# Tokenizer of a five-stage model: fp32 spread by row tiles, two-chunk sums and an unrolled schedule of four pairs in place of the bf16 split

### Which function is being tuned?

```python
x = features.reshape(b, c, h, s, w, s)                     # 64 images, 64 channels, 64 x 64 pixels, s = 4
reduce_feats = x.mean((3, 5)).reshape(b, c, hw).transpose(0, 2, 1)
unf = x.transpose(0, 1, 2, 4, 3, 5).reshape(b, c, hw, n).transpose(0, 2, 3, 1)
q = _ln(reduce_feats, ln_q_w, ln_q_b) @ Wq.T
q = q.reshape(b, hw, num_heads, d).transpose(0, 2, 1, 3)
kv = _ln(unf, ln_kv_w, ln_kv_b) @ Wkv.T
kv = kv.reshape(b, hw, n, 2, num_heads, d).transpose(3, 0, 4, 1, 2, 5)
k, v = (kv[0], kv[1])
attn = softmax(einsum('bhpd,bhpnd->bhpn', q * scale, k), axis=-1)   # 8 heads, 16 pixels of a patch
aggre = einsum('bhpn,bhpnd->bhpd', attn, v)
aggre = aggre.transpose(0, 2, 1, 3).reshape(b, hw, c)
return reduce_feats + aggre @ proj_w.T + proj_b
```

### Which lines change?

The spread is done in fp32 straight from the weights tile: each chunk's matmul takes the 32 partitions that hold its weights as a row tile of the array and writes 128 rows; two are issued one behind the other, into two banks. The three bf16 parts, their stacking and all that belongs to them go. The sums over pixels take two chunks at a time. The subtraction of the maximum moves from VectorE to GpSimd. Keys are now computed for pair n+2 and statistics for pair n+3 while pair n has its values done; key and value projections alternate chunk by chunk. The input comes in quarters of a pair. The loop is written out for all 32 pairs.

```diff
                 head_sel[lo:lo + HD, a, row] = 1.0
-                for part in range(PARTS):
-                    spread[32 * part + row, a, lo:lo + HD] = 1.0
+                near = C * img + HD * h
+                for g in range(P // 32):
+                    spread[32 * g + row, a, near:near + HD] = 1.0
...
+    NPC = 4
+    PC = PIX // NPC
+    NW = 4
+    NZ = 4
...
+    qsq = sb("tok_qsq", TOK)[:, :]
+    qr = sb("tok_qr", TOK)[:, :]
+    qn = qa = qr
...
+    rstd = sb("tok_rstd", 4 * CH)
...
+    wide = sb("tok_wide", NW * CH)
+    zp = sb("tok_zp", NZ * CH)
+    z = sb("tok_z", 2 * TOK)
...
+    KEY, VALUE, WIDE = (0, 1), (2, 3), (4, 5)
+    STAT, SCORE = 6, 7
...
+        def load(m, q):
+            at = (m % NX) * PIX + q * PC
+            sp.dma_start(xt[:, at:at + PC], x[m][:, q * PC:(q + 1) * PC]).then_inc(x_in[m % NX][q], 16)
+
+        for m in range(NX):
+            for q in range(NPC):
+                load(m, q)
+        for n in range(NP - NX):
+            for q in range(NPC):
+                need(sp, "vx", n * NCH + (q + 1) * (NCH // NPC))
+                load(n + NX, q)
 
...
+        def shift(m):
+            need(pool, "top", m + 1)
+            nc.gpsimd.tensor_tensor(patches(score[:, :]), patches(score[:, :]), over_pixels(top[:, :], CP), ALU.subtract)\
+                .then_inc(S["shifted"], 1)
+
+        def scale(m):
+            need(pool, "exp", m + 1)
+            need(pool, "rstd", m + 1)
+            need(pool, "wide_mm", m * NCH)
+            nc.gpsimd.tensor_tensor(attn[:, :], score[:, :], ring(rstd, m, 4), ALU.mult).then_inc(S["er"], 1)
+
+        for n in range(-3, NP):
+            if ok(n + 3):
+                halves(n + 3, 0)
+                halves(n + 3, 1)
+                quarters(n + 3)
+            if ok(n + 1):
+                shift(n + 1)
+            if ok(n + 3):
+                eighths(n + 3)
+                pools(n + 3)
+            if ok(n + 1):
+                scale(n + 1)
 
...
+        def project_pixels(n, c):
+
+            m, k = (n + 2, c - 1) if c else (n + 1, NCH - 1)
+            if ok(m):
+                need(pe, "kq", m * NCH + k - 1)
+            if ok(n):
+                need(pe, "zmul", n * NCH + c - 1)
+            if ok(m):
+                for half_ in range(CH // N4):
+                    at = (m % NX) * PIX + k * CH + half_ * N4
+                    key = mm(ps[:, KEY[k % 2], half_ * N4:(half_ + 1) * N4], wkc[:, :], by_patch(xt[:, at:at + N4]))
+            if ok(n):
+                for half_ in range(CH // N4):
+                    at = (n % NX) * PIX + c * CH + half_ * N4
+                    val = mm(ps[:, VALUE[c % 2], half_ * N4:(half_ + 1) * N4], wvc[:, :], by_patch(xt[:, at:at + N4]))
+            if ok(m):
+                key.then_inc(S["kx"], 1)
+            if ok(n):
+                val.then_inc(S["vx"], 1)
...
+        def score_mm(m, part):
+            need(pe, "kq", m * NCH + NG * part + NG)
+            if part == 0:
+                need(pe, "s1", m)
+                need(pe, "tok", m - 2)
+            groups(SCORE, K("head_sel"), kq, NG * part).then_inc(S["scored" if part else "score_a"], 1)
+
+        def spread_mm(m, j):
+            need(pe, "attn", m + 1)
+            need(pe, "wide", m * NCH + 2 * j)
+            for u in range(2):
+                c = 2 * j + u
+                g, a = c % NG, c // NG
+                mm(ps[:, WIDE[u], :], K("spread")[32 * g:32 * g + 32, a * P:(a + 1) * P], attn[32 * g:32 * g + 32, :])\
+                    .then_inc(S["wide_mm"], 1)
+
...
+        def project(m):
+            need(pe, "zred", m * (NCH // 2) + NCH // 2)
+            need(pe, "s1", min(m + 3, NP))
...
+            for c in range(NCH):
+                if ok(n) or ok(n + 2) or (c == 0 and ok(n + 1)):
+                    project_pixels(n, c)
+                if c == 0:
+                    if ok(n + 2):
+                        query(n + 2)
+                    if ok(n):
+                        spread_mm(n, 1)
+                if c == 1 and ok(n + 1):
+                    score_mm(n + 1, 1)
+                if c == 2:
+                    if ok(n + 3):
+                        mean_mm(n + 3)
+                    if ok(n):
+                        spread_mm(n, 2)
+                if c == 3:
+                    if ok(n + 3):
+                        var_mm(n + 3, 0)
+                    if ok(n - 1):
                         project(n - 1)
-                    if c >= LAG:
-                        value(n, s, c - LAG)
-                score_mm(n + 1, 4)
-            else:
-                project(n - 1)
-                for c in range(NCH - LAG):
-                    value(n, s, c)
-            for c in range(LAG):
-                value(n, s, NCH - LAG + c)
-                if ahead > 1:
-                    ahead_of(n + 2, (s + 2) % NX, i * 16 + 16 * ((s + 2) // NX + 1), c)
-
-        steps(pe, step)
-        project(NP - 1)
+                if c == 4:
+                    if ok(n + 3):
+                        var_mm(n + 3, 1)
+                    if ok(n):
+                        spread_mm(n, 3)
+                if c == 5 and ok(n + 3):
+                    query_centre(n + 3)
+                if c == 6:
+                    if ok(n + 2):
+                        score_mm(n + 2, 0)
+                    if ok(n + 3):
+                        query_var(n + 3)
...
+        def spread_weights(m, c):
+            need(act, "wide_mm", m * NCH + c + 1)
+            need(act, "zmul", m * NCH + c + 1 - NW)
+            A(ring(wide, c, NW), ps[:, WIDE[c % 2], :], ACT.Copy).then_inc(S["wide"], 1)
...
+
+        for n in range(-3, NP):
+            if ok(n + 2):
+                query_affine(n + 2)
+                query_scale(n + 2)
+            if ok(n):
+                spread_weights(n, 2)
+                spread_weights(n, 3)
+            if ok(n + 3):
+                for q in range(NPC):
+                    squares(n + 3, q)
+                mean_squared(n + 3)
+            if ok(n):
+                spread_weights(n, 4)
+                spread_weights(n, 5)
+            if ok(n + 1):
+                exp_pair(n + 1)
+            if ok(n):
+                base_of(n)
+                spread_weights(n, 6)
+                spread_weights(n, 7)
+            if ok(n + 3):
+                rstd_of(n + 3)
+                query_square(n + 3)
+                query_rstd(n + 3)
+            if ok(n + 1):
+                spread_weights(n + 1, 0)
+                spread_weights(n + 1, 1)
 
     @block.vector
...
+        def value(m, c):
+            need(dve, "vx", m * NCH + c + 1)
+            need(dve, "wide", m * NCH + c + 1)
+            need(dve, "zred", (m * NCH + c + 2 - NZ) // 2)
+            V.tensor_tensor(ring(zp, c, NZ), ps[:, VALUE[c % 2], :], ring(wide, c, NW), ALU.mult).then_inc(S["zmul"], 1)
+
+        def reduce(m, j):
+            need(dve, "zmul", m * NCH + 2 * j + 2)
+            if j == 0:
+                need(dve, "pj", m - 1)
+            at = (m % 2) * TOK + 2 * j * CP
+            lo = (2 * j) % NZ * CH
+            V.tensor_reduce(z[:, at:at + 2 * CP], patches(zp[:, lo:lo + 2 * CH]), AX.X, ALU.add).then_inc(S["zred"], 1)
...
-            for c in range(LAG):
-                if ahead > 0:
-                    softmax(n + 1, (s + 1) % NX, c)
-                value(n, NCH - LAG + c)
-                if ahead > 1:
-                    ahead_of(n + 2, (s + 2) % NX, c)
-            if ahead > 0:
-                softmax(n + 1, (s + 1) % NX, LAG)
...
-
-        steps(dve, step)
-        token(NP - 1, NP // NX - 1, NX - 1)
+                if c == 0 and ok(n - 1):
+                    reduce(n - 1, 3)
+                if c == 5 and ok(n + 3):
+                    variance(n + 3)
+                if c == 7 and ok(n + 3):
+                    query_norm(n + 3)
+                if ok(n):
+                    value(n, c)
+                if c == 0 and ok(n + 1):
+                    key(n + 1, NCH - 1)
+                if c and ok(n + 2):
+                    key(n + 2, c - 1)
+                if c == 2 and ok(n + 1):
+                    scaled(n + 1)
+                if c == 3:
+                    if ok(n):
+                        reduce(n, 0)
+                    if ok(n + 1):
+                        best(n + 1)
+                if c == 4:
+                    if ok(n - 1):
+                        token(n - 1)
+                    if ok(n):
+                        reduce(n, 1)
+                if c == 5 and ok(n + 1):
+                    denominator(n + 1)
+                    inverse(n + 1)
+                if c == 6:
+                    if ok(n + 1):
+                        weight(n + 1)
+                    if ok(n):
+                        reduce(n, 2)
```

More of the change, by code:

```diff
@@ L216, in tokenizer @@
     eighth = half[:, 0:PIX // 8]
-    pooled = sb("tok_pooled", 2 * TOK)
+    pooled = sb("tok_pooled", 4 * TOK)
     base = sb("tok_base", 2 * TOK)
```

(269 more changed lines are left out.)

167 lines of the change are left out of this document (28 added, 139 removed).

### What did one profiled run look like?

One profiled execution on the slowest core, in us unless ns is written; L12 is line 12 of the kernel. 1 busy time (PEld: TensorE's weight loads), 2 busy tenths in 40 slices (PEclk: granted clock), 3 DMA queues, 4 the chain that ended last, 5 costly groups with the idle time before them and its releaser, 6 DMA issues. The chain is left out here.

```text
span 2639.9 us, 36892 instructions
## 1 busy us (share of the span) xinstructions
PE 2246.3 (85%) x10552; PEld 1174.2 (44%) x10552; DVE 1998.7 (76%) x4174; ACT 1576.0 (60%) x2986; POOL 811.0 (31%) x580
## 2 busy tenths in 40 slices
PE   6999999999998788887777778787688888888886
PEld 3555555555555555664444445455222222222221
DVE  3878788888877555555999475766689989898896
ACT  4656566665654577775777556655455555554553
POOL 4444453544442000000000101101255545444554
PEclk9999999999999899988999789988799999998998
DMA  4232322323230000000000100000000000000000
GB/s 179 80 111 82 107 97 92 113 78 111 80 109 19 1 1 0 0 0 0 1 0 0 36 1 0 0 0 0 0 5 5 8 4 4 8 4 7 5 5 12
DMA packets 45062, 90.13 MB, mean 34 GB/s; under 512 B 26208, under 2 KB 40544, under 8 KB 40544
## 3 DMA queue, kind: packets, MB, share of 16 engines
q1 hardware_dynamic: 44992, 89.30, 10.1%
HBM read 72.49 MB, written 4.19 MB: 29 GB/s over the span
## 5 line engine op out<-in xcount | busy, mean ns | idle before, releaser
L1811 POOL TENSOR_TENSOR mo_acc<-mo_acc,mo_tmp 128x512 f32<-128x512 f32 x256 | 337.6, 1319 | 411.8 <-DVE mo_tmp L1898 411.5
L1749 ACT ACTIVATE mo_gbs<-psum 128x512 f32<-128x512 f32 x256 | 152.5, 596 | 275.1 <-PE psum L1659 263.3
L1407 POOL TENSOR_TENSOR ho_mr<-ho_vps,ho_tab 128x256 f32<-128x256 f32 x32 | 23.3, 727 | 941.0 <-ACT ho_vps L1356 940.8
L1666 PE MATMUL psum<-mo_hid,mo_wdown 128*64 128x512 f32 x1024 | 287.0, 640 | 0.1
L552 ACT ACTIVATE tok_wide<-psum 128x512 f32<-128x512 f32 x256 | 152.7, 597 | 211.3 <-PE psum L254 208.0
L254 PE MATMUL psum<-tok_x,tok_wkc 128*128 128x256 f32 x1024 | 263.1, 392 | 17.9 <-ACT tok_qs L573 17.1
L254 PE MATMUL psum<-tok_x,tok_wvc 128*128 128x256 f32 x1024 | 265.2, 381 | 0.6 <-DVE tok_zp L638 0.6
L638 DVE TENSOR_TENSOR tok_zp<-psum,tok_wide 128x512 f32<-128x512 f32 x256 | 175.4, 685 | 117.9 <-PE psum L254 117.3
L1892 DVE TENSOR_SCALAR mo_hid<-psum,weights_sb 128x512 f32<-128x512 f32 x256 | 190.6, 744 | 45.6 <-PE psum L1655 35.6
L254 PEld LDWEIGHTS psum<-tok_x,tok_wkc 128*128 128x128 f32 x1024 | 181.4, 189 | 85.1 <-ACT tok_qs L573 30.0
L254 PEld LDWEIGHTS psum<-tok_x,tok_wvc 128*128 128x128 f32 x1024 | 196.5, 192 | 39.0 <-DVE tok_zp L638 2.1
(11 more groups left out here) (306 smaller groups left out, 4987.9 us busy)
## 6 DMA issues: line engine op xcount, KB each, us to landing
tok_x<-x SPq DMA_DIRECT2D x32, 2048.0 KB, 7.8
tok_stack<-tok_part SPq DMA_DIRECT2D x384, 32.0 KB, 1.9
out<-mo_yb SPq DMA_DIRECT2D x64, 64.0 KB, 1.7
weights_sb<-weights_in SPq DMA_DIRECT2D x1, 1788.5 KB, 9.0
consts_sb<-consts SPq DMA_DIRECT2D x1, 1162.0 KB, 5.2
mo_stage<-experts_up SPq DMA_DIRECT2D x2, 512.0 KB, 6.5
mo_stage<-gate_rows SPq DMA_DIRECT2D x1, 768.0 KB, 10.5
mo_wdown<-experts_down SPq DMA_DIRECT2D x1, 512.0 KB, 11.5
```

Source lines behind the costliest of these rows:

```text
L1666: m = mm(ps[64 * img:64 * img + 64, Y + e % 2, :], w2[:, C * e:C * e + C], hid[e % 2][:, UT * img:UT * img + UT], start=True, stop=True)
L1749: A(gbs[e % 2], ps[:, GB + e % 2, :], ACT.Copy).then_inc(S["gbs"], 1)
L1811: G.tensor_tensor(acc[s], acc[s], tmp[e % 2], ALU.add).then_inc(S["add"], 1)
```

### How fast was the old version?

| | |
|---|---|
| median of three runs | 2639.49 us |
| span of the profiled execution | 2639.9 us |
| TensorE matmul busy | 2246.3 us, 85% |
| VectorE busy | 1998.7 us, 76% |
| ScalarE busy | 1576.0 us, 60% |
| GpSimd busy | 811.0 us, 31% |
| input `tok_x`, 32 transfers of 2048 KB, median to landing | 7.8 us |
| `tok_stack`, 384 transfers of 32 KB, median to landing | 1.9 us |

### Faster or slower?

New time over old: 1.0143, so slower.

The changed kernel takes 2677.89 us (median of 4 runs, 2676.92 to 2681.71) against 2639.93 us for the kernel before in the same series: 38.0 us more, ratio 1.0143 with a 95% interval of 1.0128 to 1.0157. The profiled execution spans 2679.8 us. The forecast was 2670 us.

The account below looks back on a forecast made before the run. TensorE was taken to bound the tokenizer: 2639.5 us plus 26 us (net +0.8 us a pair over 32 pairs) plus 5 us of longer fill gave about 2670 us, range 2635 to 2735 us.

Parts of the forecast that it names:

- TensorE sets the time, the other engines do not: In the tokenizer TensorE is the bound, idling about 0.7 us a pair; relieving the other engines buys only part of that.
- Two row tiles overlap: In the tokenizer's fp32 spread two row tiles run together, priced at 1.00 us, four such spreads 4.0 us a pair.
- tiles that do not overlap: Case for the spread: each chunk costs 0.86 us, 3.4 us a pair more, near 2780 us; chance one in ten.
- 2.2 us of spread: On TensorE in the tokenizer, the spread goes from 1.8 to 4.0 us a pair, so +2.2 us.
- 0.7 us of waits: TensorE's idle time in a tokenizer pair, mostly waits such as that for tok_qs; up to 0.7 us returned.
- 0.7 us of fewer changes between kinds of matmul: On TensorE in the tokenizer, fewer changes between kinds of matmul return about 0.7 us a pair, a guess.
- net +0.8 us a pair: Tokenizer pair: added spread less waits and fewer changes of matmul kind, +26 us over 32 pairs.
- The longer fill: At the tokenizer's start, an iteration more ahead of the first values adds about 5 us.
- The rival that made it faster: In the tokenizer, a row-tile pair costs 0.86 us and the deeper order removes 1.6 us a pair: about 2625 us; faster 0.18.

### Why was the prediction right, and which of its terms were off?

**The cause.** The fp32 spread puts more work on an engine that was already full. A bf16 matmul of the stacked parts held TensorE for 0.22 us a chunk, 1.77 us a pair; two fp32 row tiles hold it for 1.06 us, 4.23 us a pair. With the split gone and this spread put into the old order, the kernel took 2740.0 us and the tokenizer grew by 88.7 us. With the spread alone made bf16 in the new order, on the full array and without the split (which leaves out the fp32 precision of the weights), the kernel took 2605.6 us and the tokenizer fell by 77.9 us. The rest of the change gives part back: from the old order with the fp32 spread to the changed kernel the tokenizer shrinks by 52.4 us, 10.1 us of it by the work taken off VectorE. So the change is +88.7 and -52.4, 36.3 us in the tokenizer, and 38.0 us in the medians.

**TensorE sets the time, the other engines do not: right.** The forecast said that the work taken off VectorE, ScalarE and GpSimd would buy only part of the 0.7 us a pair in which TensorE idled. With the sums over pixels back at one chunk at a time and the subtraction of the maximum back on VectorE (about 1.3 us of its instructions a pair), a pair took 0.26 us more and the tokenizer 10.1 us.

**Two row tiles overlap: right.** They were priced by a group of four column tiles, 1.00 us, and took 1.06 us; the first instructions of the two start within 0.02 us of each other. With both chunks on one tile of 64 rows they took 1.91 us, a pair 3.4 us more and the kernel 2790.4 us. The forecast gave near 2780 us for tiles that do not overlap. It was near by luck: eight chunks at 0.86 us less four spreads at 1.00 us are 2.9 us a pair and near 2760 us, not the 3.4 us that it counted, and a chunk took 0.95 us. The Trainium skill, "TensorE: Matmul & The Clock Gate", section "Measured speedup vs the span model", has four row tiles of 32 rows run 3.07 times faster than one after the other. The trace agrees that they overlap: two of them in fp32 gain 1.8 times (1.91 to 1.06 us).

**The step that was mis-sized: 2.2 us of spread, less 0.7 us of waits, less 0.7 us of fewer changes between kinds of matmul, "net +0.8 us a pair".** It was 1.26 us. The spread was to add 2.2 us and added 2.46 us by its own rows, and 2.82 us in the old order, because the products beside it also grew: 0.1 us at each change between a row tile and the full array, which the forecast did not charge. The Trainium skill, "TensorEngine Tiling (Array Packing)", section "Key Properties", says that a change of tiling mode drains TensorE. The trace agrees: the key product behind a bf16 spread lasted 0.97 us where that spread was on row tiles and 0.86 us where it was on the full array. What came back, 0.7 us of waits and a guessed 0.7 us of fewer changes of kind, was 1.2 us in the rows and 1.56 us (28.55 to 26.99) between the two orders with the same spread. Most of it is one wait: the second key product stood for the query tile behind a ScalarE chain, 1.25 us from the start of the query product to the start of that key product, where such a small product takes 0.53 us, so 0.72 us of waiting. In the changed kernel, with keys two pairs ahead, it is gone, and it stays gone with VectorE's work put back; in the old order with the fp32 spread it stayed.

**The small terms.** The longer fill was to cost 5 us. It cost 7.5 us, at a granted clock of 0.50 from 30 to 36 us, and the shorter tail gave 7.5 us back, which was not forecast. The excess per pair applies to 29 full steps and not to 32. The net of a pair was 0.46 us too small, 15 us over 32 pairs; the three missing steps and the tail take 11 us off again. So the sum of 30.5 us came near the 36.3 us of the tokenizer (38.0 us in the medians) partly by luck: the range held the time, while the net of a pair was off by more than half of its forecast.

**The rival that made it faster**, about 2625 us, had a pair of row tiles at 0.86 us and all changes of tile hidden. Neither came: 1.06 us, and 0.1 us more for a product behind it. Its sum did not give 2625 us either: four spreads at 0.86 us are 1.7 us more than before, and the 1.6 us of waits and changes that it took off only balance them, which with 5 us of fill is about 2645 us.

### What carries over to other kernels?

Before taking a precision split away, price what replaces it on the engine that is full, and not the transfers and copies that go: here twelve transfers, a ScalarE copy and two GpSimd subtractions a pair lay off the path, and 2.5 us more of spread lay on it. Test a bundled change by its parts: this one held a spread that cost 89 us and a rest (order, lighter VectorE, written-out loop) that gave 52 us back. And charge each change of the array's shape to the products beside it; for two short tiles it can eat the whole gain of running them together.

### What did the runs show of the hardware?

- Two bf16 row tiles of 32 rows and 512 columns took 0.31 us together, two full-array matmuls one after the other 0.43 us. With the fp32 product behind them it was 1.28 against 1.29 us: no gain. A product in front took 0.96 against 0.87 us.
- Groups of the same shape back to back save a little: two groups of column tiles in a row took 1.85 us (504.86 to 506.71), while single ones took 0.99 to 1.00 us each.
- The stages behind the tokenizer are the same code, and yet took 1772.3 us before, 1775.9 us after, 1787.8 us with bf16 row tiles and 1780.0 us with the bf16 full array in the profiled executions. The cause is open. For changes of 10 us in one stage, the start of the next stage is the better mark: by it the two bf16 kernels are 3.8 us apart and not 11.7.
